# Two first-layer groups, then two second-layer groups, on TensorE

### What is the reference?

```python
# attention part: an additive mask from a 64-wide context
sim = (ctx @ Wq.T) . (ctx @ Wk.T) summed over heads, scaled      # 256 x 256 for each batch
mask = sim >= (76th largest of its row)
A = sigmoid(sim) * mask;  A = (A + A.T) / 2
x = x + (1 - g) * layernorm(x) + g * A                           # g = sigmoid(gamma_raw)
# feed-forward part: every expert is computed, two of them count
z = layernorm(x)
combine = top-2 softmax weights of z @ gate_w, times alpha       # tokens x 8
h = gelu(einsum('th,ehi->eti', z, fc1_w) + fc1_b)
y = einsum('eti,eih->eth', h, fc2_w) + fc2_b
x = x + einsum('eth,te->th', y, combine)
```

### Which lines change?

TensorE does the first-layer groups of two steps, then the second-layer groups of the two steps before them. The buffers `h_hi` and `h_lo` become four, and VectorE's sums come in pairs, at the same places of its loop as the pairs of second-layer groups. The landing buffer of weights `w_sb` shrinks to the three experts that use it.

```diff
-LAG = 2
+LAG = 3
...
-        w_sb = sb("w_sb", [P, EXPERTS, 2, CH, HID])
+        w_sb = sb("w_sb", [P, len(POOL_HI), 2, CH, HID])
...
+        def downs_of(s):
+
+            if s == STEPS:
+                return s - 2, s - 1
+            return (s - 3, s - 2) if s % 2 and s >= 3 else ()
...
         # TensorE
-            for s in range(STEPS + LAG):
+            for s in range(STEPS + 1):
...
-                if s >= LAG:
-                    down(s - LAG)
+                for behind in downs_of(s):
+                    down(behind)
...
         # VectorE
-            for s in range(STEPS + LAG):
+            for s in range(STEPS + 1):
...
-                if b < BATCHES and e == B2_AFTER + LAG + 1:
-                    add_biases(b)
                 if s == STEPS:
                     hidden_lo(STEPS - 1)
-                if s >= LAG:
-                    add_expert(s - LAG)
+                for behind in downs_of(s):
+                    if behind % EXPERTS == B2_AFTER + 1:
+                        add_biases(behind // EXPERTS)
+                    add_expert(behind)
```

### What did one profiled run look like?

The page is one execution under the profiler, slowest core; times in us unless marked ns, Lnnn a source line. Parts: engine busy times, 40 slices in busy tenths (PEclk is TensorE's granted clock), DMA queues, the critical chain, the costliest instruction groups (busy, mean ns, idle before and its releaser), DMA issues.

```text
span 122.4 us, 2780 instructions
## 1 busy us (share of the span) xinstructions
PE 115.7 (95%) x890; PEld 107.6 (88%) x890; DVE 95.1 (78%) x412; ACT 83.5 (68%) x208; POOL 73.7 (60%) x91
## 2 busy tenths in 40 slices
PE   6995999899999999999999999999999999999990
PEld 3542665799999999999999999999999999999990
DVE  0088898989999999999998899999957229722581
ACT  4288898799998895499857954995546455556500
POOL 3089999759899735656694356466943444844400
PEclk9999999999999999999999999999999999999999
DMA  1999969999994000020000000200000002000002
GB/s 54 211 348 415 360 157 218 222 284 161 186 209 84 11 5 0 0 94 3 0 0 0 5 3 0 86 3 5 0 0 0 5 0 86 3 0 5 0 0 86
DMA packets 3488, 10.12 MB, mean 83 GB/s; under 512 B 432, under 2 KB 976, under 8 KB 3472
## 3 DMA queue, kind: packets, MB, share of 16 engines
q0 software_dynamic: 1584, 5.77, 20.7%
q1 hardware_dynamic: 1888, 4.16, 10.3%
HBM read 8.81 MB, written 1.05 MB: 81 GB/s over the span
## 4 chain that ended last, share of the span: by engine, by line
PE 82%; DVE 9%; POOL 3%; issue 2%; ACT 2%; DVEq 0%
PE p_h L472 37%; PE p_y L494 35%; PE p_y L378 2%; DVE acc L1122 2%; PE p_g L427 2%; DVE top L941 1%; PE p_a L403 1%; POOL w_lo L698 1%; PE p_s L363 1%; PE p_x L415 1%; ACT act_waste L563 1%; POOL rstd L683 1%; PE p_s L446 1%; DVE above L901 1%; PE p_g L435 1%
## 5 line engine op out<-in xcount | busy, mean ns | idle before, releaser
L719 POOL TENSOR_TENSOR h_lo<-h_act,h_hi 128x512 fp32r<-128x512 f32 x31 | 40.2, 1300 | 28.6 <-ACT h_hi L603 25.2
L595 ACT ACTIVATE h_act<-p_h,small_sb 128x256 f32<-128x256 f32 x64 | 26.7, 469 | 21.3 <-PE p_h L472 21.0
L472 PE MATMUL p_h<-xt_hi,w_hi 128*128 128x256 f32 x128 | 32.8, 280 | 0.1
L472 PE MATMUL p_h<-xt_hi,w_lo 128*128 128x256 f32 x128 | 32.6, 278 | 0.0
L1122 DVE SCALAR_TENSOR_TENSOR acc<-p_y,comb,acc 128x256 f32<-128x256 f32 x55 | 23.9, 475 | 11.2 <-PE p_y L494 10.5
L494 PE MATMUL p_y<-w_hi,h_hi 128*128 128x256 f32 x126 | 25.7, 285 | 0.0
L472 PE MATMUL p_h<-xt_lo,w_hi 128*128 128x256 f32 x128 | 25.1, 278 | 0.0
L494 PE MATMUL p_y<-w_hi,h_lo 128*128 128x256 f32 x126 | 24.9, 280 | 0.0
L494 PE MATMUL p_y<-w_lo,h_hi 128*128 128x256 f32 x126 | 24.9, 279 | 0.0
L472 PEld LDWEIGHTS p_h<-xt_hi,w_hi 128*128 128x128 f32 x128 | 24.1, 188 | 0.4 <-issue 0.4
L472 PEld LDWEIGHTS p_h<-xt_hi,w_lo 128*128 128x128 f32 x128 | 24.1, 188 | 0.0
(11 more groups left out here) (148 smaller groups left out, 192.2 us busy)
## 6 DMA issues: line engine op xcount, KB each, us to landing
w_lo<-w POOLq DMA_DIRECT2D x6, 512.0 KB, 5.9
w_hi<-w POOLq DMA_DIRECT2D x5, 512.0 KB, 7.5
w_sb<-w SPq DMA_DIRECT2D x3, 512.0 KB, 6.1
x_sb<-x SPq DMA_DIRECT2D x1, 768.0 KB, 9.1
out<-acc SPq DMA_DIRECT2D x3, 256.0 KB, 2.5
x_sb<-x SPq DMA_DIRECT2D x1, 256.0 KB, 4.6
out<-acc SPq DMA_DIRECT2D x2, 128.0 KB, 2.0
attn_sb<-attn SPq DMA_DIRECT2D x1, 192.0 KB, 4.7
```

The lines of the kernel that those rows point to most:

```text
L472: last = nc.tensor.matmul(tiled(p_h[s % 2])[:, c, :], w_[:, e, 0, k, c * P:(c + 1) * P], v[:, b % 2, k, :], start=n == 0, stop=n == len(pr ...
L595: last = nc.scalar.activation(h_act[:, s % 2, c], tiled(p_h[s % 2])[:, c, :], ACT.Gelu, bias=b1_sb[:, e, c:c + 1])
L719: nc.gpsimd.tensor_tensor(h_lo[:, s % (LAG + 1)], h_act[:, s % 2], h_hi[:, s % (LAG + 1)], ALU.subtract).then_inc(h_lo_ready, 1)
```

### How long did it take before?

| | |
|---|---|
| median of 3 runs | 124.1 us (124.0 to 124.27) |
| the profiled execution, its own time | 124.19 us |
| its span in the profile | 122.4 us |
| TensorE products, busy | 115.7 us (95%) |
| VectorE, busy | 95.1 us (78%) |
| ScalarE, busy | 83.5 us (68%) |
| GpSimd, busy | 73.7 us (60%) |
| granted TensorE clock | 1.0 in every slice |
| chain that ended last, TensorE's share | 82% |

### What was expected?

The prediction took TensorE to bound the kernel, never idle in the loop; 124.1 us plus 0.7 us lost at the first batch's transposes of xn gave 124.8 us, range 123.8 to 125.8.

### What happened to the run time?

Run time went up by 4.2%.

The changed kernel took 129.17 us (129.0 to 130.36), the kernel before in the same runs 124.05 us. The ratio is 1.042, 95% interval 1.038 to 1.045: slower by 5.1 us.

A forecast was written before the change was run, and what follows sets the result against it.

The forecast's parts named there:

- No idle time to recover and no gain at the end: TensorE in the loop is never idle; the last three second-layer groups, final sum and store keep their order: no gain.
- the possible gain of 1.2 us from more quick ones: TensorE's groups: 30 more of 64 at the quick pace, 0.04 us apart, giving 123.6 us; chance of faster 0.18.
- The transposes of xn in the first batch lose 0.7 us: TensorE reaches them near 41.0 us, but xn comes no sooner; second tile's start near 41.9 in place of 41.2 us.
- neither engine does less before that point: First batch, VectorE and GpSimd ahead of xn: their work is not reduced, so xn comes no sooner.
- For xn in the second and third batch, a tie: Second batch's transposes started 1.36 us after xn was done, so asking about 1.4 us sooner ties; third alike.
- Other early needs look smaller and add nothing: First batch, fourth and sixth first-layer groups' buffers and weights: needed sooner, but nothing added for them.

### Why was the prediction wrong, and where it was right?

The kernel took 129.17 us where 124.8 us, at most 125.8 us, was predicted. The direction and the kind of cost, TensorE waiting for VectorE because it asks sooner, were right. The size was not, and most of the cost arose at a place that the prediction had put at nothing.

The main cause: TensorE's order of two and two reaches the places where it needs VectorE one second-layer group (1.4 us) sooner, while VectorE, busy for 59 of 62 us in the loop's first three batches, had only about 1 us to spare there and then delivered later still. TensorE's new order alone, with VectorE's sums left one by one, took 128.99 us, nearly the whole loss; the new buffers alone took 124.11 us, the time of before. Six waits on TensorE sum to 4.86 us, and the span grew by 4.8 us: 2.86 us at the mask and the PSUM bank behind it, 1.45 us at xn, 0.35 us at ScalarE's gelu and 0.20 us at the end.

Point by point:

- No idle time to recover and no gain at the end: right. TensorE's quick and slow groups stayed mixed (1.36 to 1.42 us), so the possible gain of 1.2 us from more quick ones did not come. The end even lost 0.20 us, as the bias sum now stands between VectorE's last pair of sums.
- The transposes of xn in the first batch lose 0.7 us: the place was right, the size was half. It lost 1.45 us, because the step from "neither engine does less before that point" to xn's old time took it that xn would also come no later. It came 1.02 us later: 0.52 us in which VectorE stood idle where a sum had run before, 0.84 us more for one operation that met a whole GpSimd operation, less 0.36 us for another that no longer did. The count closes: TensorE asked at 41.25 us in place of 42.42, 1.17 us sooner; xn was given 1.02 us later; and there had been 0.73 us of slack (xn started at 41.14 us, and with the 0.55 us from that start to the transposes that the changed kernel shows they could have run at 41.69 us). 1.17 + 1.02 - 0.73 is 1.46 us.
- For xn in the second and third batch, a tie: this came so, the transposes start there without a wait. But TensorE had by then lost time at the mask in the same batch.
- Other early needs look smaller and add nothing: this is the step that failed. The transposes of the mask stand behind an odd first-layer group too, two steps ahead of those of xn, and the prediction did not name them. Together with the bank behind them they cost TensorE 0.18, 1.36 and 1.32 us in the three batches, over half of the loss. I had not set VectorE's rows for the mask (59.01 us) beside the transposes of it (60.70 us), a spare of about a microsecond that the earlier request and a VectorE 1.82 us late use up. The gelu's 0.35 us in front of the fourth first-layer group had been put at nothing as well.

A second reason lay behind the mask. VectorE takes the sum that frees a PSUM bank after the mask, so TensorE stands twice at one place. With only the transposes of the mask and of xn moved back by one group the kernel became slower, 132.57 us: the waits at xn went, the one at the mask moved to the bank and grew to 2.60 us. With that sum taken ahead of the mask as well, and only the mask's transposes moved, it took 127.39 us, and the wait at the mask was gone, though the mask came no earlier. The pairing of VectorE's sums is not the main cause, though alone, under the old order, it is ruinous (136.6 to 140.0 us): with TensorE two and two, pairs or single sums are 129.17 and 128.99 us. The single sums stand at other waits, though, so the equal times do not mean equal paths.

The Trainium skill, page "Perfetto Trace Analysis", section "Optimization Strategies", says to work on the engine that TensorE idles for. The traces agree only in part: with 7.4 us of VectorE's sums left out, 2.3 of the 5.1 us came back, since the waits follow the order of the work as much as its amount.

The 1.82 us by which the second batch's mask came late can be read from VectorE's rows: 0.98 us were carried over from the first batch, 0.99 us came by the second sum that the pair puts ahead of the logits, and from the logits to the mask VectorE gained 0.15 us. What stays open is how much of the 0.98 us is VectorE's own (it was 1.02 us late at xn) and how much the feedback of TensorE's waits; no run took these apart. Nor was the wait at xn in the first batch removed by itself: its 1.45 us rest on the trace.

### What carries over to other kernels?

When an engine's work is regrouped, average busy shares do not show what it costs; list every place where it takes something from another busy engine, and for each subtract how much sooner it asks from the slack of that place. Do it for all hand-overs of a batch, not for the one found first, and look at whether the giving engine also gives later. Where two waits stand at one place, removing one may only show the other; here the second was for a PSUM bank that is freed behind the very work that is late.

### What did the runs show of the hardware?

In two places a short VectorE operation with two tensors in SBUF lasted to the end of a GpSimd operation beside it, or a little longer. `chosen`, 128 x 16, took 0.22 us for one tile and 1.27 us for the other, from 59.62 us to 60.89 us, while GpSimd made a low part from 59.53 to 60.86 us; `b_parts` took 1.56 us in the changed kernel, from 36.43 us, where GpSimd had begun a sum of 1.28 us at 36.42 us. In the kernel before it took 0.72 us, from 36.04 us, and the GpSimd operation beside it ended at 36.49 us. VectorE's weighted sums, which read one tensor from PSUM, kept their 0.87 us beside GpSimd (61.62 us, GpSimd from 61.78 to 63.06 us). The Trainium skill, page "GPSIMD Engine Reference", section "1. Specifications", says that GpSimd's SBUF interfaces are shared with VectorE's when that has two SBUF inputs; the trace agrees. Between the two kernels such meetings changed the mask by 0.36 us, `chosen` by 0.61 us and `b_parts` by 0.84 us, without any change in their code.

Ahead of the first MAX8 of step e = 3, where the program loads a register and branches, VectorE was idle for 0.52 us in the first batch of the changed kernel, for none in the second and for 0.30 us in the third. In the kernel before a sum of 0.85 us runs there, and no idle time is shown in any of the three. Why the three batches differ no run shows.

In the kernel with pairs alone, the granted clock of TensorE fell to half, its lower level of 1.2 GHz, behind the first long wait; in the kernel with the transposes moved back it stayed at full speed behind a wait of 2.60 us, in the executions that were profiled. The first, in stretches of 3 us (busy time of each engine, then the granted clock, the DMA share and GB/s):

```profile
33.00:36.00 3.00, 1.04 (x10) 0.87 (x8) 2.81 (x11) 2.97 (x8) 2.86 (x7) 1.00 1.05 195
36.00:39.00 3.00, 3.00 (x15) 3.00 (x16) 2.58 (x4) 1.84 (x6) 3.00 (x3) 0.51 0.75 149
```

and the second:

```profile
60.00:63.40 3.40, 0.81 (x7) 0.62 (x7) 3.30 (x11) 3.37 (x11) 2.49 (x3) 1.00 0.01 2
63.40:66.00 2.60, 2.59 (x22) 2.60 (x23) 1.66 (x5) 1.51 (x4) 2.60 (x3) 1.00 0.00 0
```

At half the clock 15 products began in 3 us, at full clock 22 in 2.6 us, so a part of the 139.1 us of the pairs alone is a slower clock. In the four executions of that kernel the mean granted clock was 0.963, 0.987, 0.963 and 0.972 of full speed, with times of 139.95, 136.63, 140.03 and 138.25 us: it fell in each, and the time follows it. The kernel with the transposes moved back had 1.0, 0.962, 1.0 and 0.987, with 131.82, 136.45, 131.78 and 133.31 us, so the same kernel met both clocks, and the length of one wait does not tell them apart.
